# Attention in a 1-core kernel: the values products of two heads accumulate in one PSUM bank

**Trace summary.** One profiled execution on the slowest core, in us unless ns is written; L12 is line 12 of the kernel. 1 busy time (PEld: TensorE's weight loads), 2 busy tenths in 40 slices (PEclk: granted clock), 3 DMA queues, 4 the chain that ended last, 5 costly groups with the idle time before them and its releaser, 6 DMA issues.

```text
span 1168.1 us, 23474 instructions
## 1 busy us (share of the span) xinstructions
PE 1070.0 (92%) x8385; PEld 453.6 (39%) x8385; DVE 901.4 (77%) x1413; ACT 827.3 (71%) x1512; POOL 337.6 (29%) x788
## 2 busy tenths in 40 slices
PE   5979999979999979999999999999999989899990
PEld 2412222212222212222222254444444454799990
DVE  3689999979999979999999955433333879856565
ACT  2669999979999979999999964433334665245554
POOL 0476653243222242221312202000000000647762
PEclk9879999989999989999999999999999989999995
DMA  3313421041210322101201027010000000567864
GB/s 115 139 38 82 97 68 59 30 97 41 56 36 33 78 49 57 41 30 34 76 30 40 30 74 265 10 28 19 18 18 18 18 20 17 171 196 234 240 190 124
DMA packets 65511, 88.13 MB, mean 75 GB/s; under 512 B 28578, under 2 KB 39818, under 8 KB 64882
## 3 DMA queue, kind: packets, MB, share of 16 engines
q1 hardware_dynamic: 52434, 70.94, 20.0%
q0 software_dynamic: 10208, 13.45, 5.0%
q10 hardware_dynamic: 2758, 2.28, 0.7%
HBM read 60.83 MB, written 25.76 MB: 74 GB/s over the span
## 4 chain that ended last, share of the span: by engine, by line
PE 72%; ACT 13%; DVE 6%; issue 4%; DMA 4%; POOL 1%; SPq 0%; ACTq 0%; DVEq 0%; POOLq 0%
PE PS L1632 19%; PE PS L1618 11%; PE PS L1769 9%; PE PS L1759 9%; PE PS L1962 7%; PE PS L1603 6%; PE PS L1972 3%; ACT ctx_sb L813 3%; ACT xnT L813 3%; ACT xn L813 3%; ACT o_sum L820 3%; DVE mx L1078 2%; DMA m_dram<-m_turned 2%; PE PS L1531 1%; PE PS L1537 1%
## 5 line engine op out<-in xcount | busy, mean ns | idle before, releaser
L1078 DVE TENSOR_REDUCE mx<-PS 128x1 f32<-128x1024 f32 x512 | 591.3, 1213 | 25.1 <-PE PS L1603 18.7
L1618 PE MATMUL PS<-big 59*128 59x512 bf16 x1024 | 208.7, 392 | 10.6 <-DMA big<-m_dram 10.6
L1603 PE MATMUL PS<-big 56*128 56x512 bf16 x1024 | 202.1, 384 | 9.8 <-DVE mx L1078 9.5
L813 ACT ACTIVATE xn<-PS 128x512 f32<-128x512 f32 x340 | 182.9, 599 | 19.9 <-PE PS L1618 10.9
L813 ACT ACTIVATE xnT<-PS 128x512 f32<-128x512 f32 x340 | 182.6, 598 | 19.9 <-PE PS L1618 10.9
L813 ACT ACTIVATE ctx_sb<-PS 128x512 f32<-128x512 f32 x344 | 184.9, 599 | 14.9 <-PE PS L1618 6.0
L642 POOL TENSOR_SCALAR m_top<-mx 128x1 f32<-128x1 f32 x256 | 72.4, 287 | 373.3 <-DVE mx L1078 372.7
L1208 DVE TENSOR_TENSOR ctx_sb<-big,PS 128x512 f32<-128x512 f32 x128 | 87.8, 687 | 116.3 <-PE PS L1769 70.4
L865 ACT ACTIVATE big<-PS,col_sb 128x512 f32<-128x512 f32 x128 | 87.8, 687 | 123.1 <-PE PS L1759 113.1
L701 POOL DMA_INDIRECT late<-xn_dram,gate_p x47 | 54.5, 1159 | 311.6 <-DVE gate_p L1409 274.0
L1618 PEld LDWEIGHTS PS<-big 59*128 59x128 bf16 x1024 | 54.7, 93 | 223.2 <-ACT xn L813 61.9
(11 more groups left out here) (249 smaller groups left out, 1063.3 us busy)
## 6 DMA issues: line engine op xcount, KB each, us to landing
big<-in_w_in SPq DMA_DIRECT2D x47, 512.0 KB, 4.4
o_dram<-o_sum SPq DMA_DIRECT2D x64, 256.0 KB, 2.0
big<-parts_dram POOLq DMA_DIRECT2D x42, 128.0 KB, 4.6
w_bufs<-in_w SPq DMA_DIRECT2D x16, 256.0 KB, 2.6
big<-in_w_out SPq DMA_DIRECT2D x2, 2048.0 KB, 11.4
w_bufs<-o_dram SPq DMA_DIRECT2D x3, 1024.0 KB, 10.1
big<-parts_dram SPq DMA_DIRECT2D x62, 48.0 KB
big<-m_dram SPq DMA_DIRECT2D x128, 3.0 KB
```

What stands on the lines that cost most here:

```text
L813: nc.scalar.activation(probs[i % SLOTS][:, r, :], PS[:, SB + n % SLOTS, :], ACT.Exp, scale=DH ** -0.5).then_inc(exp_done, 1)
L1078: v.tensor_reduce(mx[:, b % 2, 2 * u + half:2 * u + half + 1], PS[:, MB + 2 * half:MB + 2 * half + 2, :].rearrange("p b n -> p (b n)"), AX ...
L1603: mm = pe.matmul(PS[:, MB + 2 * half + k, :], q_all[rows_of, h, t * P:(t + 1) * P], k_all[rows_of, h, half * CH:(half + 1) * CH], start=Tr ...
L1618: pe.matmul(PS[:, SB + n % SLOTS, :], k_all[rows_of, h, at:at + P], q_all[rows_of, h, qc * CH:(qc + 1) * CH], start=True, stop=True).then_ ...
```

**Timings so far.**

| What | Value |
|---|---|
| Time, median of 3 runs | 1175.51 us (1175.15 to 1175.64) |
| The profiled execution: its time, its span | 1169.91 us, 1168.1 us |
| Busy share of the span: TensorE, VectorE, ScalarE, GpSimd | 92%, 77%, 71%, 29% |
| Attention, by the slices of the page | about 85 to 690 us of the span |
| TensorE idle before the values product (L1632), released by ScalarE's copy | 8.5 + 8.2 + 7.8 us in the three groups of the page |
| VectorE idle before the maxima reduction (L1078), x512 | 25.1 us, 18.7 of it released by TensorE's maxima product |
| Copy of the output bank, 128x512 f32 | 593 ns |
| Gather `w_bufs<-o_dram`, 1024 KB, issue to landing | 10.1 us |
| Mean granted TensorE clock | 0.966 |

**Reference program.**

```python
# x: (1, 2048, 128) f32; 16 heads of width 8
x = conv1d(xn, conv_w, kernel 3) + conv_b
q, k, v = split(x @ wqkv.T + bqkv, 3)          # each (16 heads, 2048, 8)
scores = einsum('bhqd,bhkd->bhqk', q, k) / sqrt(8)
attn = softmax(scores, axis=-1)
ctx = einsum('bhqk,bhkd->bhqd', attn, v)        # back to (2048, 128)
x = layernorm(x + ctx @ wo.T + bo)
...                                             # 8 dense experts, a second layer with a scan, 16 routed experts
```

**Change tried.** Heads 2g and 2g+1 form a duo. A duo's stationary columns are 27 wide: the even head's nine, nine zeros, the odd head's nine. The even head's product starts at column 0 and writes its output to rows 0 to 8 of each band and zeros to rows 9 to 17; the odd head's starts at column 9 and adds zeros to rows 0 to 8 and its own output to rows 9 to 17. Both accumulate in the bank, with one copy and one store per duo, so only the even head's first product waits for a copy. The number, size and order of the products stay. The DRAM tensor of outputs has half the columns, and the gathers are done for even and odd heads apart. Several small tiles of the second layer move into the freed space of `v_cols`, which grows from 2336 to 3488 columns; the rows of `wo` are permuted on the host to suit the new order of heads.

```diff
@@ -27,6 +27,8 @@
 GROUP = 64
 KEYS = N // 2
 VROW = DH + 1
+DUO = 3 * VROW
+DUOS = H // 2
 VW = 32
 QUADS = P // VW
 BLOCKS = C * H
...
@@ -166,8 +168,8 @@
         late = sb("late", [P, N])
         gate_c = late
         ones_row = sb("ones_row", [1, P])
-        v_cols = sb("v_cols", [P, T * H * VROW + VW])
-        V = v_cols[:, 0:T * H * VROW].rearrange("p (t h w) -> p t h w", t=T, h=H)
+        v_cols = sb("v_cols", [P, T * DUOS * DUO + VW])
+        V = v_cols[:, 0:T * DUOS * DUO].rearrange("p (t g w) -> p t g w", t=T, g=DUOS)
         o_sum = sb("o_sum", [P, 2, CH])
         tmpT = sb("tmpT", [P, N])
         ctx_sb = sb("ctx_sb", [P, T, P])
...
@@ -217,14 +219,20 @@
         s1 = sT[:, :].rearrange("p (t d) -> p t d", t=T)
         y1 = xcT[:, :].rearrange("p (t d) -> p t d", t=T)
         y2 = tmpT[:, :].rearrange("p (t d) -> p t d", t=T)
+        freed, at = {}, T * P
+        for name, w in (("top", T * 8), ("top_i", T * 8), ("wgt", 2 * T), ("mask", T * E1 // 2), ("n_tiles", E1),
+                        ("end", E1), ("pos", 2 * T), ("pos_i", 2 * T), ("te_thr", T), ("te", NT),
+                        ("y_mom", RING * 2), ("y_st", RING * 6), ("top_f", 2 * T)):
+            freed[name] = v_cols[:, at:at + w]
+            at += w
         tri_bf = sb("tri_bf", [P, 2 * P], BF16)
         rms = sb("rms", [P, T])
         route = w1_buf[:, :, :].rearrange("p a f -> p (a f)")
         rp, place = (route[:, i * T * E1:(i + 1) * T * E1].rearrange("p (t e) -> p t e", t=T) for i in range(2))
         tot, upto = (route[:, i * T * E1:(i + 1) * T * E1].rearrange("p (e t) -> p e t", t=T) for i in range(2, 4))
         rs = sb("rs", [P, T])
-        top = sb("top", [P, T, 8])
-        top_i = sb("top_i", [P, T, 8], U32)
+        top = freed["top"].rearrange("p (t k) -> p t k", k=8)
+        top_i = freed["top_i"].bitcast(U32).rearrange("p (t k) -> p t k", k=8)
         near_i, far_i = (gate_rest[:, :, :].rearrange("p t e -> p (t e)")[:, i * 2 * T:(i + 1) * 2 * T].bitcast(U32)
                          .rearrange("p (k t) -> p k t", k=2) for i in range(2))
         slots = den[:, :, :].rearrange("p a q -> p (a q)")
...
@@ -265,7 +273,7 @@
         PS = ctx.enter_context(nc.psum_tensor("PS", [P, 8, CH], F32))
         parts_dram = nc.dram_tensor("parts_dram", [2, PARTS, P, N], BF16, kind="Internal").ap()
         m_dram = nc.dram_tensor("m_dram", [BLOCKS, P, VW], BF16, kind="Internal").ap()
-        o_dram = nc.dram_tensor("o_dram", [C, P, H, CH], F32, kind="Internal").ap()
+        o_dram = nc.dram_tensor("o_dram", [C, P, DUOS, CH], F32, kind="Internal").ap()
         inv_dram = nc.dram_tensor("inv_dram", [C, H, CH], F32, kind="Internal").ap()
 
         def mat(name):
...
@@ -531,27 +540,35 @@
                     sp.dma_start(q_all[g * GROUP + MROW:g * GROUP + KS, h, qc * CH:(qc + 1) * CH], turned)\
                         .then_inc(m_rows, 16)
 
-            def store_output(b):
-                sp.wait_ge(o_copied, b + 1)
-                if b > 0:
-                    sp.wait_ge(o_out, 16 * b)
-                qc, h = block_of(b)
-                sp.dma_start(o_dram[qc, :, h, :], o_sum[:, b % 2, :]).then_inc(o_out, 16)
+            def store_output(d):
+                sp.wait_ge(o_copied, d + 1)
+                if d > 0:
+                    sp.wait_ge(o_out, 16 * d)
+                sp.dma_start(o_dram[d // DUOS, :, d % DUOS, :], o_sum[:, d % 2, :]).then_inc(o_out, 16)
 
             def gather_outputs(qc):
-                sp.wait_ge(o_out, 16 * H * (qc + 1))
+                sp.wait_ge(o_out, 16 * DUOS * (qc + 1))
                 if qc > 0:
                     sp.wait_ge(ctx_ready, qc)
-                quads = o_dram[qc].rearrange("(j r) h n -> r h j n", r=VW)
-                sp.dma_start(den[:, :, :], quads[DH].rearrange("h j (s n) -> h s j n", s=8)).then_inc(den_back, 16)
-                sp.dma_start(o_parts[qc][:, :, :], quads[0:DH].rearrange("r h j n -> (r h) j n")).then_inc(o_back, 16)
+                quads = o_dram[qc].rearrange("(j r) g n -> r g j n", r=VW)
+                for odd in range(2):
+                    at = slice(odd * GROUP, (odd + 1) * GROUP)
+                    sp.dma_start(den[at, :, :], quads[odd * VROW + DH].rearrange("g j (s n) -> g s j n", s=8))\
+                        .then_inc(den_back, 16)
+                for odd in range(2):
+                    at = slice(odd * GROUP, (odd + 1) * GROUP)
+                    sp.dma_start(o_parts[qc][at, :, :], quads[odd * VROW:odd * VROW + DH]
+                                 .rearrange("r g j n -> (r g) j n")).then_inc(o_back, 16)
 
             def spread_inverses(qc):
                 sp.wait_ge(den_inv, qc + 1)
                 sp.dma_start(inv_dram[qc].rearrange("h (s n) -> (h s) n", s=8), den[:, 0, :]).then_inc(inv_out, 16)
                 sp.wait_ge(inv_out, 16 * (qc + 1))
                 sp.wait_ge(parts_sum, qc + 1)
-                sp.dma_start(o_parts[qc][:, 0, :], inv_dram[qc].unsqueeze(0).broadcast_to([DH, H, CH])).then_inc(inv_back, 16)
+                for odd in range(2):
+                    inverses = inv_dram[qc, odd * DUOS:(odd + 1) * DUOS]
+                    sp.dma_start(o_parts[qc][odd * GROUP:(odd + 1) * GROUP, 0, :],
+                                 inverses.unsqueeze(0).broadcast_to([DH, DUOS, CH])).then_inc(inv_back, 16)
 
             for b in range(BLOCKS + 3):
                 if b < BLOCKS:
...
@@ -559,8 +576,8 @@
                 if EARLY + b < H:
                     load_keys(sp, EARLY + b, 0)
                     load_keys(sp, EARLY + b, 1)
-                if b >= 3:
-                    store_output(b - 3)
+                if b >= 3 and (b - 3) % 2 == 1:
+                    store_output((b - 3) // 2)
                     if (b - 3) % H == H - 1:
                         gather_outputs((b - 3) // H)
                 if b > H and b % H == 9:
...
@@ -621,8 +638,10 @@
             nc.gpsimd.memset(zeros[:, :], 0.0).then_inc(consts_set, 1)
             pool.wait_ge(consts_set, 1)
             ch.step(nc.gpsimd.memset(m_cols[:, :], 0.0))
-            ch.step(nc.gpsimd.memset(V[:, :, :, DH:VROW], 1.0))
-            ch.step(nc.gpsimd.memset(v_cols[:, T * H * VROW:T * H * VROW + VW], 0.0))
+            ch.did(nc.gpsimd.memset(V[:, :, :, DH:VROW], 1.0))
+            ch.did(nc.gpsimd.memset(V[:, :, :, VROW:2 * VROW], 0.0))
+            ch.did(nc.gpsimd.memset(V[:, :, :, DUO - 1:DUO], 1.0))
+            ch.step(nc.gpsimd.memset(v_cols[:, T * DUOS * DUO:T * DUOS * DUO + VW], 0.0))
             nc.gpsimd.memset(ones_row[:, :], 1.0).then_inc(consts_set, 1)
             pool.wait_ge(consts_set, 2)
             ch.step(nc.gpsimd.memset(reset[:, :, :], 1.0))
...
@@ -653,11 +672,11 @@
             def sum_quads(qc):
 
                 at = slice(qc * CH, (qc + 1) * CH)
-                pool.wait_ge(den_back, 16 * (qc + 1))
+                pool.wait_ge(den_back, 32 * (qc + 1))
                 for j in range(1, QUADS - 1):
                     ch.step(nc.gpsimd.tensor_tensor(den[:, 0, :], den[:, 0, :], den[:, j, :], ALU.add))
                 nc.gpsimd.tensor_tensor(den[:, 0, :], den[:, 0, :], den[:, QUADS - 1, :], ALU.add).then_inc(den_sum, 1)
-                pool.wait_ge(o_back, 16 * (qc + 1))
+                pool.wait_ge(o_back, 32 * (qc + 1))
                 parts = o_parts[qc]
                 ch.step(nc.gpsimd.tensor_tensor(ctxT[:, at], parts[:, 0, :], parts[:, 1, :], ALU.add))
                 ch.step(nc.gpsimd.tensor_tensor(ctxT[:, at], ctxT[:, at], parts[:, 2, :], ALU.add))
...
@@ -781,8 +800,10 @@
                 act.wait_ge(proj_mm, n)
                 if c == 0:
                     act.wait_ge(consts_set, 2)
-                nc.scalar.copy(V[:, c * TC:(c + 1) * TC, :, 0:DH],
-                               PS[:, bank_of(n), :].rearrange("p (t h d) -> p t h d", t=TC, h=H)).then_inc(proj_act, 1)
+                v_of = PS[:, bank_of(n), :].rearrange("p (t g o d) -> p t g o d", t=TC, g=DUOS, o=2)
+                nc.scalar.copy(V[:, c * TC:(c + 1) * TC, :, 0:DH], v_of[:, :, :, 0, :]).then_inc(even_set, 1)
+                nc.scalar.copy(V[:, c * TC:(c + 1) * TC, :, 2 * VROW:2 * VROW + DH], v_of[:, :, :, 1, :])\
+                    .then_inc(proj_act, 1)
             act.wait_ge(split_done, 3)
             for c in range(C):
                 at = slice(c * CH, (c + 1) * CH)
...
@@ -813,18 +834,18 @@
                     nc.scalar.activation(probs[i % SLOTS][:, r, :], PS[:, SB + n % SLOTS, :], ACT.Exp,
                                          scale=DH ** -0.5).then_inc(exp_done, 1)
 
-            def copy_output(b):
-                act.wait_ge(pv_done, TC * (b + 1))
-                if b >= 2:
-                    act.wait_ge(o_out, 16 * (b - 1))
-                nc.scalar.copy(o_sum[:, b % 2, :], PS[:, PVB, :]).then_inc(o_copied, 1)
+            def copy_output(d):
+                act.wait_ge(pv_done, 2 * TC * (d + 1))
+                if d >= 2:
+                    act.wait_ge(o_out, 16 * (d - 1))
```

(43 more changed lines are left out.)

**Predicted.** It took TensorE's wait for the bank copy to pace attention, and VectorE to become the limit after the change. The terms 6.3 + 0.4 - 0.6 gave a gain of about 6 us, so 1169.5 us, range 1165.5 to 1175.5.

**Effect.** Change in run time: -1.2%.

The changed kernel takes 1158.55 us (median; 1157.29 to 1161.77) against 1175.33 us for the kernel before in the same comparison (1169.38 to 1175.64). The ratio is 0.988, with a 95% interval of 0.9862 to 0.9897, so about 14 us faster. The profiled executions differ by 12.6 us in their spans (1168.1 and 1155.5 us).

The account below looks back on a forecast made before the run.

Parts of the forecast that it names:

- VectorE's floor: Attention blocks: VectorE, 98.87% busy, becomes the limit at 9.30 us; gain about 0.11 us per block, 6.3 us over 58.
- the other terms: Last two blocks, without maxima: 0.4 us gained; four more ScalarE copies ahead of the attention: 0.6 us lost.
- TensorE's pace: Attention blocks: with half of the 0.39 us waits gone, TensorE needs about 9.2 us per block on average.
- The wait for the copy: Values product, once per block: TensorE's 0.39 us wait for ScalarE's bank copy paces attention; 32 of 63 such waits go.
- The wait that stays: Every second attention block: the remaining 0.4 us wait should be hidden, since two halves of the maxima are buffered in PSUM.
- What the change adds: Ahead of attention: four ScalarE copies, 0.6 us; zero fills off the path; more transfers per gather and spread of inverses.
- the strongest way to slower: Chunk-end gathers: four transfers landing 5 us later cost 15 us over three boundaries, about 1184 us; unlikely (any slowdown 0.09).

**Why the prediction named the right direction and half the size.**

**The main cause.** The kernel became faster because ScalarE makes 32 copies of the output bank fewer. ScalarE's exponentials feed TensorE through three score banks, and a copy of 0.59 us between them holds TensorE up once per block, by the values product that waits for the copy and by the exponentials that come late behind it. Without it in every second block, the blocks of the attention went from 9.40 us to 9.14 us, or 9.14 and 9.22 us in turn, and the last transpose of the maxima starts 11.6 us earlier (672.0 to 660.4 us). Of these, 11.0 us lie in 55 blocks, in three stretches outside the start and the boundaries. Another 1.6 us lie in the first three blocks (32.3 us before, 30.7 us after), and most of that is not shown to be the copies' doing: with the store alone put back, these blocks took 31.6 us. With copy, store and wait put back, the changed kernel took 1176.6 us; with the copy alone put back 1171.2 us; with the store alone put back 1160.4 us, beside 1158.2 us for the changed kernel.

**VectorE's floor: the step that failed.** The prediction said that VectorE would become the limit at 9.30 us per block, because it was busy for 98.87% of a block of 9.41 us, and so counted a gain of 0.11 us per block and 6.3 us in all. The direction was right, and the size was under half of the 14 us. The floor is 9.14 us: eight reductions at 1.127 us from start to start on average, and 0.12 us for a transpose. When all the waits of TensorE for a copy were taken away, the pace stayed at exactly that, 0.26 us under the 9.40 us of before. So VectorE does become the limit in the blocks of 9.14 us; in the others, of 9.22 us, TensorE is still up to 0.08 us behind it. The error is in reading busy time as work. A reduction is shown with 1.21 us, but the next one can start 1.127 us after it, so that 0.08 us of it lie under its successor. A successor that comes up to 0.08 us late leaves no idle time in the profile. Between 300 and 400 us the profile showed 1.1 us of idle time. At 9.40 us per block the stretch would have had 2.8 us to give (10.64 blocks, 0.26 us each), so more than half of it was hidden. With the copy alone put back, VectorE was even shown 99.50% busy in such a stretch, at 9.34 us per block.

The Trainium skill says as much, in "Perfetto Trace Analysis", section "Optimizing Scalar/DVE Operations": the profiled latency of such an instruction has a part, its write acknowledgement, that overlaps with the next instruction. The trace agrees that they overlap, with 1.21 us shown and 1.127 us from start to start; that the 0.08 us between them are the acknowledgement, no run shows.

The floor could have been read from the trace of the kernel before. Just behind the reciprocals of the denominators, which VectorE takes once per chunk and which hold its reductions up by 0.46 us, it has a block of 9.14 us, from the transpose at 299.18 us to that at 308.32 us, and two more like it in the later chunks. With 9.14 us in the place of 9.30, TensorE's own figure would have set the pace of the prediction: 9.41 less 9.215 us in 58 blocks are 11.3 us, and with the 0.4 and -0.6 us of the other terms the sum is 11 us and the time about 1164 us. The measured 1158.55 us lies another 6 us lower. The profiled pair differs by 12.6 us, 1.5 us more than that sum; most of the rest goes with the scatter of the times, since the level of 1175.51 us that the prediction started from was 2 to 3 us above the medians that the kernel before showed in more runs (1172.5 and 1173.1 us).

**TensorE's pace: the right number, in part by luck.** The prediction gave TensorE about 9.2 us per block on average, by taking half of a wait of 0.39 us away. The changed kernel takes 9.14 and 9.22 us in turn, a mean of 9.18 us, and a few blocks early on, behind the boundaries and with the reciprocals of the denominators take 9.40 to 9.58 us. Over 57 blocks, 9.40 less 9.18 gives 12.5 us; the stretches between the boundaries gave 11.0 us for 55 blocks. But the two blocks of a duo gained 0.44 us together, and that was not 0.39 us of waiting for the copy: it was a wait worth less and a delay that the prediction did not have, as follows.

**The wait for the copy: only part of the cause.** The prediction named TensorE's wait for the copy, 0.39 us each, as what paced the blocks. The wait is there in the rows, but it hides a second one. With copy, store and wait put back, the blocks took 9.43 and 9.40 us in turn; with the added copy kept and TensorE not waiting for it, with the store or without, 9.26 and 9.40 us; with neither, 9.14 and 9.22 us. So for the two blocks of a duo the wait is worth 0.16 us and the copy as such 0.30 us; in the 55 blocks of the three stretches that is 4.6 us and 7.7 us. Without the wait TensorE runs into its next score product 0.31 us late, because the exponentials that free its bank stand behind the copy. The prediction's sum did not suffer from this, since the change takes copy and wait away together, and the two parts, 0.46 us, happen to come near the 0.39 us of the rows. A change that had taken away the wait alone would have been overrated.

**The wait that stays: nearly right.** The prediction had the wait of every second block fully hidden. It costs at most 0.08 us there (9.22 against 9.14 us), and 2.2 us in the 55 blocks. With these waits taken away as well the kernel took 1157.8 us, against 1158.2 us with them, which is no measurable gain.

**What the change adds: small, as forecast.** The start lost 0.5 us (0.6 forecast), within the scatter of that start. The gathers, in four transfers instead of two, cost little: the block with the stall took 17.1 us at the first chunk boundary and 16.5 us at the second before, 18.1 and 16.1 us in the changed kernel, and 16.7 to 18.3 and 16.2 to 17.7 us in the runs built on it, whose gathers are the same. The two together are 0.3 to 1.2 us longer than in the one trace of before, and the third boundary showed no such stall. So the strongest way to slower, 15 us for three boundaries, did not come. The store of every second block was given no gain; put back alone, it left the blocks at 9.14 and 9.22 us, and the 2.1 us that the whole kernel took longer are within the scatter.

**What to carry to other kernels.**

Ahead of an engine that is shown nearly full, take its floor from the start-to-start distance of instructions that wait for nothing, for example just behind a stall or behind other work on that engine, and not from its busy share. If a row says that an engine waited for a copy, ask what that engine would wait for next with the wait gone: work in the middle of a producer's queue delays all that stands behind it, and dropping the work was worth more here than dropping the wait (12.3 against 4.6 us in 55 blocks). Two engines at 96% and 99% of a stretch have to be sized separately, since the gain ends at the second one's floor.

**What was not expected of the hardware.**

VectorE's reductions of 128x1024 f32 from PSUM are shown with 1.21 us and follow each other at 1.127 us. The overlap held in all undisturbed blocks of the changed kernel, and at a busy share of 98.87% the blocks could still become 2.8% shorter (9.40 to 9.14 us), of which the idle time showed 1.1%.

ScalarE's copy of 128x512 f32 takes 620 ns from SBUF and 592 ns from PSUM. The Trainium skill, in "Perfetto Trace Analysis", section "Optimizing Scalar/DVE Operations", gives ScalarE a higher access overhead on SBUF than on PSUM, 93 against 51 ns; the trace agrees on the sign, with 28 ns.

After the attention the two kernels with an added copy for which TensorE does not wait took 501 us in their one profiled execution each, where the others took 494 to 497 us, with a lower granted clock in a part of it (0.87 against 1.00). Nothing in that part was changed, and the cause stays open, as does the part of the two kernels' times that it makes up.
